# Three and five late expert groups, their weights loaded one by one, and gathers released by half batches

**Profiler page.** How to read it: one execution, slowest core, us unless ns; L and a number is a source line. 1 busy time by engine, 2 the same in 40 slices (tenths; PEclk the granted TensorE clock), 3 DMA queues, 4 the chain that set the end, 5 groups by cost and what they waited for, 6 DMA issues and landing times.

```text
span 585.7 us, 8931 instructions
## 1 busy us (share of the span) xinstructions
PE 449.9 (77%) x2811; PEld 371.1 (63%) x2818; DVE 323.2 (55%) x982; ACT 279.6 (48%) x572; POOL 265.4 (45%) x309
## 2 busy tenths in 40 slices
PE   0670799999898999999999847517989999598600
PEld 0570799999897744554554436406988999597500
DVE  4565467333531349999999997672354333233072
ACT  2651344444354488888889764402433444143200
POOL 4057777767430514555000000757776535513554
PEclk9999999999989999999999966556999999799855
DMA  9994333424634201111000000112433434525442
GB/s 272 286 360 157 104 122 125 123 84 120 177 91 106 59 10 32 36 37 31 5 2 0 0 2 2 53 41 91 130 115 116 109 104 128 175 79 141 124 117 72
DMA packets 75234, 57.70 MB, mean 99 GB/s; under 512 B 8497, under 2 KB 67761, under 8 KB 75057
## 3 DMA queue, kind: packets, MB, share of 16 engines
q1 hardware_dynamic: 47408, 30.86, 18.1%
q0 software_dynamic: 8192, 16.79, 9.4%
q10 hardware_dynamic: 19584, 9.44, 5.4%
HBM read 30.46 MB, written 26.61 MB: 97 GB/s over the span
## 4 chain that ended last, share of the span: by engine, by line
PE 38%; DVE 22%; DMA 13%; POOL 10%; issue 9%; ACT 3%; SPq 2%; ACTq 0%; POOLq 0%; DVEq 0%
PE bank L1331 15%; POOL slot_rows L560 7%; PE bank L1319 4%; PE bank L1320 4%; PE bank L1321 4%; DMA total<-slot_rows 4%; DMA seed<-slot_rows 4%; DMA slot_rows<-xn,sure 3%; DVE x_res L1103 2%; PE bank L1301 2%; POOL sig_i L576 2%; DVE scan L1170 2%; DVE stats L837 2%; PE bank L1409 2%; PE bank L1315 1%
## 5 line engine op out<-in xcount | busy, mean ns | idle before, releaser
L576 POOL DMA_INDIRECT yg<-slot_rows,back x64 | 63.7, 996 | 84.3 <-DVE x_res L1103 65.2
L725 ACT ACTIVATE fgt<-bank,p_sb 128x256 f32<-128x256 f32 x128 | 50.3, 474 | 102.1 <-PE bank L1321 102.1
L1054 DVE TENSOR_TENSOR y_rot<-bank,r_sb 128x256 f32<-128x256 f32 x64 | 27.1, 424 | 129.8 <-PE bank L1331 129.8
L560 POOL DMA_INDIRECT slot_rows<-xn,sure x40 | 39.5, 987 | 125.5 <-DVE sure L923 112.9
L725 ACT ACTIVATE cand<-bank,p_sb 128x256 f32<-128x256 f32 x128 | 50.3, 474 | 66.6 <-PE bank L1321 66.5
L1319 PE MATMUL bank<-x_hi,w_hi 128*128 128x256 f32 x256 | 80.4, 314 | 1.4 <-DVE x_lo L1030 1.4
L1320 PE MATMUL bank<-x_lo,w_hi 128*128 128x256 f32 x256 | 74.7, 292 | 0.0
L1321 PE MATMUL bank<-x_hi,w_lo 128*128 128x256 f32 x256 | 74.7, 292 | 0.0
L1331 PE MATMUL bank<-w_two,fgt 128*128 128x128 f32 x512 | 64.6, 281 | 0.0
L1331 PEld LDWEIGHTS bank<-w_two,fgt 128*128 128x128 f32 x512 | 62.3, 198 | 0.0
L1331 PE MATMUL bank<-w_two,cand 128*128 128x128 f32 x512 | 62.3, 275 | 0.0
(11 more groups left out here) (261 smaller groups left out, 879.7 us busy)
## 6 DMA issues: line engine op xcount, KB each, us to landing
slot_rows<-y_rot ACTq DMA_DIRECT2D x70, 128.0 KB, 2.8
slot_rows<-zeros SPq DMA_DIRECT2D x2, 2560.0 KB, 15.2
total<-slot_rows SPq DMA_DIRECT2D x38, 128.0 KB, 2.5
seed<-slot_rows SPq DMA_DIRECT2D x32, 128.0 KB, 2.4
x_res<-x SPq DMA_DIRECT2D x4, 512.0 KB, 5.9
w_two<-w_ffn SPq DMA_DIRECT2D x8, 256.0 KB, 9.0
out<-x_res SPq DMA_DIRECT2D x8, 256.0 KB, 2.4
ninp<-w_ffn SPq DMA_DIRECT2D x3, 512.0 KB, 3.8
```

The source lines that it names most:

```text
L560: po.indirect_dma_start(out=slot_rows, out_offset=bass.IndirectOffsetOnAxis(ap=idx[:, i:i + 1], axis=0), in_=xn_all[i // TB][:, i % TB, :] ...
L576: po.indirect_dma_start(out=dst[:, t, :], out_offset=None, in_=slot_rows[0:NST * P, :], in_offset=bass.IndirectOffsetOnAxis(ap=back[:, k, ...
L725: ac.activation(hT[s][:, c, :], ps_h[s][c], ACT.Gelu, bias=bias).then_inc(q.gelu_done, 1)
L1054: dv.tensor_tensor(y_sb[s], ps_y[s], bias.unsqueeze(1).to_broadcast([P, GT, D]), ALU.add).then_inc(q.y_ready, 1)
```

**Starting point.**

| what | value |
|---|---|
| time, median of three runs | 586.23 us (585.23 to 592.15) |
| the profiled execution: its time | 587.51 us |
| the profiled execution: its span | 585.7 us |
| TensorE matmul busy | 449.9 us (77%) |
| VectorE busy | 323.2 us (55%) |
| ScalarE busy | 279.6 us (48%) |
| GpSimd busy | 265.4 us (45%) |
| chain that ended last, by engine | TensorE 38%, VectorE 22%, DMA 13%, GpSimd 10%, issue 9% |
| granted TensorE clock, mean | 0.913 of full |

**Task.**

```python
x = x + 0.5 * moe(layernorm(x))          # layer m = 0
x = x + gated_recurrence(layernorm(x))   # conv, gates, scan over 512 tokens, 8 batches
x = x + 0.5 * moe(layernorm(x))          # layer m = 1

def moe(x):                              # T = 4096 tokens, E = 8, top 2, cap = 1280
    topk_scores, topk_experts = top_k(softmax(x @ Wr.T), 2)
    for e in range(E):
        kept     = first cap eligible tokens of e, in token order
        overflow = eligible tokens of e past cap
        y[kept] += (gelu(x @ W1[e] + b1[e]) @ W2[e] + b2[e])[kept] * score
        y[overflow] = gelu(x @ fw1 + fb1) @ fw2 + fb2       # the fallback expert
        overflow tokens are eligible for no later expert
```

**Change tried.** The number of late groups that run in the pipeline is 3 in the first layer and 5 in the second, with two more weight buffers that lie over the first four buffers of normalised rows (now one tensor). The weights of late group j are issued ahead of the rows of group `first_late + 2 * j`, with `first_late = STATIC - 2 * N_LATE[m] - 2` (24 and 20), instead of two (three in the second layer) together ahead of group 28 and, in the first layer, the third ahead of group 34. In the second layer the gathers wait by halves of a batch (256 tokens), with 16 entries in `need`, except the last batch, which waits as a whole; each entry is capped at 37, or at 38 where the list is longer than five groups.

```diff
-N_LATE = 3
-NG = STATIC + N_LATE
+N_LATE = (3, 5)
+NG = tuple(STATIC + n for n in N_LATE)
+LATE_BUFS = 5
...
+HALF = TB // 2
+NEEDS = (B, 2 * B)
...
-        w_late = [*(v[:].rearrange("p c n -> p (c n)") for v in (ninp, drive)), w_fb[:]]
+        w_late = [*(v[:].rearrange("p c n -> p (c n)") for v in (ninp, drive)), w_fb[:],
+                  *(xn_rows[:, 2 * h:2 * h + 2, :, :].rearrange("p s t d -> p (s t d)") for h in range(2))]
...
-                for n in range(NG):
-                    if n == STATIC - 4:
+                first_late = STATIC - 2 * N_LATE[m] - 2
+                for n in range(NG[m]):
+                    if n == first_late:
                         sp.wait_ge(landed, (m + 1) * NT)
                         sp.wait_ge(late_known, m + 1)
-                        for j in range(N_LATE - 1 + m):
-                            late_weights(j)
+                    if n in range(first_late, first_late + 2 * N_LATE[m], 2):
+                        late_weights((n - first_late) // 2)
                     if m == 0 and n == STATIC + 2:
                         rest_groups()
-                        late_weights(N_LATE - 1)
...
             def rows_for_out(b):
-                wait_rows(1, b)
-                for k in range(TOP_K):
-                    if b >= 2:
+                if b >= 2:
+                    for k in range(TOP_K):
                         po.wait_ge(yg_in[b % 2][k], landed_by(1, b - 2))
-                    for t in range(TB):
-                        fetch_row(1, b, k, t, back_rows[b * TOP_K + k], yg_in[b % 2][k])
+                parts = 1 if b == B - 1 else 2
+                for h in range(parts):
+                    wait_rows(1, 2 * b + h + 2 - parts)
+                    for k in range(TOP_K):
+                        for t in range(h * HALF, (h + 3 - parts) * HALF):
+                            fetch_row(1, b, k, t, back_rows[b * TOP_K + k], yg_in[b % 2][k])
...
             def finish_route(m):
-                step(dv.tensor_scalar(used[:], ps_upto[:, :, TB - 1::TB].rearrange("p e b -> p b e"), float(GS - 1), None, ALU.add))
+                tiles = NT // NEEDS[m]
+                step(dv.tensor_scalar(used[m][:], ps_upto[:, :, tiles - 1::tiles].rearrange("p e b -> p b e"), float(GS - 1), None,
+                                      ALU.add))
...
+                if m:
+                    step(dv.scalar_tensor_tensor(cap[:], late_upto[:, E - 1:E], float(GS), fb_f[:], ALU.mult, ALU.add))
+                    step(dv.tensor_scalar(cap[:], cap[:], float(N_LATE[m] * GS), float(NG[m]), ALU.is_gt, ALU.add))
+                    dv.tensor_scalar(need[m][:], f, cap[:, 0:1], None, ALU.min)
+                else:
+                    dv.tensor_scalar(need[m][:], f, float(NG[m] + 1), None, ALU.min)
```

More of the change, by code:

```diff
@@ L43 @@
 MANY = STATIC * GS // E
-REST_ROWS = ((T * TOP_K - 1) // MANY - N_LATE) * GS + FB_SLOTS
+REST_ROWS = ((T * TOP_K - 1) // MANY - min(N_LATE)) * GS + FB_SLOTS
 REST_GROUPS = REST_ROWS // GS
-N_LIST = N_LATE + REST_GROUPS
+N_LIST = max(N_LATE) + REST_GROUPS
+HALF = TB // 2
+NEEDS = (B, 2 * B)
 FB_TILE0 = E * TPE
@@ L128, in macaron @@
         nbias = sb("nbias", [P, NT])
-        xn = [sb(f"xn{s}", [P, TB, D]) for s in range(NXN)]
+        xn_rows = sb("xn_rows", [P, NXN, TB, D])
+        xn = [xn_rows[:, s, :, :] for s in range(NXN)]
         xnT = [sb(f"xnT{s}", [P, KSZ - 1 + S]) for s in range(2)]
@@ L167, in macaron @@
         late_row = [sb(f"late_row{m}", [P, N_LIST], I32) for m in range(2)]
-        b1_late = sb("b1_late", [P, N_LATE, NI])
-        b2_late = sb("b2_late", [P, N_LATE, D])
+        b1_late = sb("b1_late", [P, LATE_BUFS, NI])
+        b2_late = sb("b2_late", [P, LATE_BUFS, D])
         most = sb("most", [P, 1])
@@ L177, in macaron @@
         fill = [sb(f"fill{m}", [P, GPE], I32) for m in range(2)]
[L178 to L182, removed]
+        cap = sb("cap", [P, 1])
+        used = [sb(f"used{m}", [P, NEEDS[m], E], I32) for m in range(2)]
+        group_of = sb("group_of", [P, NEEDS[1], E])
+        used_last = sb("used_last", [P, NEEDS[1], E])
+        need_f = sb("need_f", [P, NEEDS[1]])
+        need = [sb(f"need{m}", [P, NEEDS[m]], I32) for m in range(2)]
         cum = sb("cum", [P, NT + 1], BF16)
@@ L227, in macaron @@
               for v in (total, seed) for k in range(NC_) for h in range(2)]
-        xn_all = [*(v[:] for v in xn), *(rows_of(h, TB) for v in (ninp, drive) for h in halves(v))]
+        xn_all = [*xn, *(rows_of(h, TB) for v in (ninp, drive) for h in halves(v))]
         hT = [v[:].rearrange("p c (k n) -> p (c k) n", n=GS) for v in (fgt, cand)]
@@ L263, in macaron @@
         recur_in = sem("recur_in")
-        late_in = [sem(f"late_in{j}") for j in range(N_LATE)]
+        late_in = [sem(f"late_in{j}") for j in range(max(N_LATE))]
         w_in = [sem(f"w_in{e}") for e in range(E)]
@@ L371, in rest_at @@
         def rest_at(m, u):
-            return u if m else N_LATE - 1
+            return u if m else LATE_BUFS - 1
         def loaded_by(m, n):
-            return (m * len(range(n % XG, NG, XG)) + n // XG + 1) * 16
+            return (m * len(range(n % XG, NG[0], XG)) + n // XG + 1) * 16
         def scattered_by(m, i):
@@ L433, in rest_group @@
                             sp.wait_ge(q.y_ready, STATIC + g + 1)
-                        at = slice(N_LATE + g, N_LATE + g + 1)
+                        at = slice(N_LATE[m] + g, N_LATE[m] + g + 1)
                     else:
@@ L437, in rest_group @@
                         sp.sem_inc(held, 1)
-                        at = bass.ds(g + N_LATE, 1)
+                        at = bass.ds(g + N_LATE[m], 1)
                     e = sp.value_load(late_e[m][0:1, at], min_val=0, max_val=E)
@@ L548, in scatter_slots @@
                 if m:
-                    po.wait_ge(progress, NG + 1)
+                    po.wait_ge(progress, NG[0] + 1)
                 else:
@@ L569, in wait_rows @@
             def wait_rows(m, b):
-                n = po.value_load(need[0:1, b:b + 1], min_val=1, max_val=NG + 1)
-                po.wait_ge(progress, n + m * (NG + 1))
+                n = po.value_load(need[m][0:1, b:b + 1], min_val=1, max_val=NG[m] + 1)
+                po.wait_ge(progress, n + m * (NG[0] + 1))
                 hold()
@@ L691, in last_rows @@
             def last_rows(m):
-                store_y(m, NG - 1)
-                stored(m, NG - 2)
-                stored(m, NG - 1)
+                store_y(m, NG[m] - 1)
+                stored(m, NG[m] - 2)
+                stored(m, NG[m] - 1)
             def moe_stage(m):
@@ L700, in rest_group @@
                 def rest_group(g, u):
-                    at = slice(N_LATE + g, N_LATE + g + 1) if isinstance(g, int) else bass.ds(g + N_LATE, 1)
+                    at = slice(N_LATE[m] + g, N_LATE[m] + g + 1) if isinstance(g, int) else bass.ds(g + N_LATE[m], 1)
                     row = ac.value_load(late_row[m][0:1, at], min_val=0, max_val=(NST - GT) * P)
@@ L979, in finish_route @@
             def finish_route(m):
-                step(dv.tensor_scalar(used[:], ps_upto[:, :, TB - 1::TB].rearrange("p e b -> p b e"), float(GS - 1), None, ALU.add))
+                tiles = NT // NEEDS[m]
+                step(dv.tensor_scalar(used[m][:], ps_upto[:, :, tiles - 1::tiles].rearrange("p e b -> p b e"), float(GS - 1), None,
+                                      ALU.add))
             def plan_needs(m):
[L984 to L987, removed]
+                n, u = NEEDS[m], used[m]
+                g, last, f = group_of[:, 0:n, :], used_last[:, 0:n, :], need_f[:, 0:n]
+                step(dv.tensor_scalar(u[:], u[:], GS.bit_length() - 1, None, ALU.arith_shift_right))
+                dv.scalar_tensor_tensor(g, u[:], float(E), iota_e[:, 0:n, :], ALU.mult, ALU.add)
+                dv.tensor_scalar(last, u[:], float(GPE), None, ALU.is_ge)
+                step(dv.tensor_scalar(is_late[:], u[:, n - 1, :], float(GPE), None, ALU.is_ge))
                 step(dv.tensor_tensor_scan(late_upto[:], ones_row[:, 0:E], is_late[:], 0.0, ALU.mult, ALU.add))
@@ L990, in plan_needs @@
                 step(dv.tensor_tensor(late_shift[:], late_shift[:], iota_e[:, 0, :], ALU.subtract))
[L991 to L995, removed]
+                step(dv.tensor_tensor(last, last, late_shift[:].unsqueeze(1).to_broadcast([P, n, E]), ALU.mult))
+                step(dv.tensor_tensor(g, g, last, ALU.add))
+                step(dv.tensor_reduce(f, g, AX_X, ALU.max))
+                step(dv.tensor_scalar(f, f, 1.0 - E, 1.0, ALU.add, ALU.max))
+                if m:
[4 more added lines that the diff above has]
+                    dv.tensor_scalar(need[m][:], f, float(NG[m] + 1), None, ALU.min)
             def plan_weights(m):
@@ L1019, in plan_list @@
                 step(dv.tensor_tensor(rest_f[:], fb_f[:], last_f[:], ALU.subtract))
-                dv.tensor_scalar(rest[m][:], rest_f[:], -float(N_LATE * GS), 0.0, ALU.add, ALU.max).then_inc(late_known, 1)
```

(15 more changed lines are left out.)

**Outcome.** Run time went down by 3.1%.

The changed kernel takes 570.13 us (median of ten runs, 567.33 to 574.18), the kernel before 589.87 us over ten runs. The ratio is 0.969, with a 95% interval of 0.965 to 0.974: 3.1% faster. The ratio goes by the means of the runs, which are 18.2 us apart (588.6 and 570.5 us); the medians are 19.7 us apart. The profiled execution took 567.29 us, its span is 565.5 us, 20.2 us shorter than the span before.

The account below looks back on a forecast made before the run. Bounds: bunched weight transfers delaying row loads until TensorE runs dry, and two serial late groups holding the last gathers. 586.2 - 6 - 6 - 8.3 - 1 = 565 us, 8 times in 10 between 557 and 576.

Parts of the forecast that it names:

- Serial groups into the pipeline: End of second layer: two late groups, pipelined, end near 549 us, so the last sixteen gathers start 8.3 us earlier.
- Half batches: Second layer's gathers: 1 us, as batch 5's first half may go ahead; little more while GpSimd is full.
- Weights spread in the second layer: Row loads behind three weight sets: spreading relieves 9 us, 3 us taken back for delayed row loads, leaving 6 us.
- The relief: Time won in each layer by not bunching weights, slow matmuls behind the second layer's gap included: 9 us each.
- Weights spread in the first layer: Row loads behind two sets, third set included: 9 us relief, 3 us taken back, 6 us carried through the recurrence.
- The way to the other side: Every weight transfer delays a row load by 3.8 us or more, outweighing 27 us relief: 589 us; within 2% had 0.11.

**Why the prediction was right in its sum, and wrong in two of its terms.**

The forecast was 565 us from 586.2 us, a gain of 21 us in four terms. Measured were 570.13 us, a gain of 18.2 us by the means, 19.7 us by the medians and 20.2 us between the two traces; the kernel before came to 589.87 us over ten runs, 3.6 us above the value the sum began with.

The main cause of the gain is the end of the second layer. Two late groups used to run serially, one after the other with nothing beside them, and GpSimd's gathers of the last two batches (6 and 7) waited for both; now they run in the pipeline and are done before GpSimd has gathered batch 5. From the result of group 33 to the last gather 30.7 us pass instead of 41.2, which is half of the 20.2 us between the two traces. With one-by-one weights, three pipelined groups and whole batches this stretch took 44.5 us, with five 34.7 us, with five and half batches 30.7 us. What is left of it is the pace of GpSimd: 24 gathers, one every 1.25 us, without a pause.

- **Serial groups into the pipeline, 8.3 us.** The wait was right: 8.7 us in front of batch 6 are 0.3 us now. What it left out is that a late group in the pipeline is counted as stored only behind later ones, so with whole batches the gathers of batch 5 start 5.8 us behind the result of group 33 and not 3.9 us as before. With five pipelined groups and whole batches the stretch took 34.7 us, 6.5 us less than in the kernel before, and 9.9 us less than with one-by-one weights and serial groups, which had run in part at half clock.
- **Half batches, 1 us.** This term was mis-sized, and its reason was too narrow. The prediction looked only at batch 5 and took GpSimd to be full anyway. With one-by-one weights and serial groups, half batches took the kernel from 578.52 to 574.17 us, as the first half of batch 6 could be gathered ahead of the wait. With five pipelined groups they bring batch 5's first gather from 5.8 to 1.9 us behind the result of group 33, and take 4.0 us off the stretch. Together the two terms of the end were 9.3 us in the sum, and 10.5 us in the traces.
- **Weights spread in the second layer, 6 us.** Right within a microsecond. Groups 16 to 33 took 64.7 us instead of 69.6, 5.0 us less. The relief, put at 9 us, was 8.7 us (the gap in front of the result of group 26); 3.7 us of it were taken back around it, where the sum had 3. With three sets the stretch took 62.6 us one by one and 69.6 us in a bunch, with five 64.7 or 65.4 us against 73.7 us. With the bunches back in both layers, and nothing else undone, the kernel took 582.84 us.
- **Weights spread in the first layer, 6 us.** Mis-sized: the last result of the layer came 3.8 us earlier, 3.0 us of which lie in groups 16 to 33 and 0.6 us ahead of the first result, where nothing was changed. In the three other traces with the same first layer it came 4.1 to 5.0 us earlier. The relief was put at 9 us as in the second layer, but only two sets and then one stood together here. The interval in front of the result of group 26 fell from 7.18 to 3.65 us and the one of group 32 from 5.67 to 3.73 us, 5.5 us together. The intervals of groups 22 (3.50 to 4.68) and 27 (3.44 to 4.47) grew by 2.2 us together, beside the spread sets. What was gained went whole through the recurrence between the two layers, as forecast: the second layer's first result came 210.1 us after the first layer's last one before, and 210.2 us after.
- **The way to the other side, 589 us.** This rival of the forecast had each of eight weight transfers delay the next load of a group's rows by its whole 3.8 us, 30 us in all. With the weight transfers cut from 512 KB to 4 KB groups 16 to 28 of both layers together gained 2.5 us, some 0.3 us a set. The larger price of a bunch doesn't depend on the bytes: five sets took SyncE 10.8 us to issue, and 10.45 us with 4 KB transfers, and the gap behind them fell only from 15.5 to 13.1 us. Spread out, the issues lie in front of a wait for a result that SyncE has anyway: in the changed kernel a row load behind such a set started 0.45 us after the result it waits for (471.76 and 471.31 us). Where the part of a spread set's cost that doesn't go with its bytes comes from isn't shown.

The errors lean both ways, and that the sum came out near is in part luck. Against the traces it had 2.2 us too much in the first layer, 1.0 us too much in the second, 1.2 us too little at the end, and nothing for the 0.9 us of groups 0 to 16: 21.3 us against 20.2. The steps that failed are the relief in the first layer, carried over from a larger bunch, and the half batches, taken to help batch 5 alone.

The Trainium skill, in "DMA: Bandwidth & Descriptors", section "Issuing engines are not separate DMA queues", says that starting transfers from several engines saves only the sequencer's time for starting them, "which is usually small relative to the DMA itself". Here it is not small: 2.1 us or more for a set of three transfers, ahead of a row load that lands in 2.4 us by the median of the profile. Where that sentence and these rows differ, the rows decide. Whether another engine's queue would have hidden it as well wasn't tried.

**What to carry to other kernels.**

Read a stall behind prefetches by what the issuing engine did in it: where its issues fill the gap, fewer bytes help little, and an issue placed ahead of a wait that is there anyway costs far less. Work at the end that is run one piece at a time holds up all that waits for its last piece: GpSimd stood idle for 8.7 us before, and for 12.0 us where the serial groups ran in part at half clock. Finer waits pay even where the consumer looks full, if its work reaches over a wait.

**What the runs showed of the hardware.**

In a bunch SyncE's issues of 0.33 to 0.36 us come about every 0.52 us within most sets, and a set, with the register load that finds its expert, every 2.1 to 2.9 us with 512 KB of weights and every 2.1 to 2.5 us with 4 KB.

The granted clock fell to 0.50 behind a stall without a matmul (500 to 505 us, in the kernel before and with five sets in a bunch). With one-by-one weights and serial groups it was 0.50 from 530 to 540 us, where TensorE was busy for 5.90 of 10.00 us, and in the like stretch of the kernel before, with 5.80 of 10.00 us, it was 0.83. The same sixteen matmuls of a serial group took 3.78 us at 0.50 and 2.05 us in the next group, as the timeline of TensorE with three late groups and whole batches shows:

```profile
534.46 3.78 PE L1365 MATMUL bank<-ninp,cand 128*128 128x128 f32 x16 [3.02 <-ACT cand L715]
...
544.81 2.05 PE L1365 MATMUL bank<-drive,cand 128*128 128x128 f32 x16 [0.93 <-ACT cand L715]
```
